# Small attention of a three-attention block: two heads per score bank, two slots per batch in place of four

**Profile.** How to read it: one execution, slowest core, us unless ns; L and a number is a source line. 1 busy time by engine, 2 the same in 40 slices (tenths; PEclk the granted TensorE clock), 3 DMA queues, 4 the chain that set the end, 5 groups by cost and what they waited for, 6 DMA issues and landing times.

```text
span 1142.5 us, 26103 instructions
## 1 busy us (share of the span) xinstructions
PE 1094.7 (96%) x9264; PEld 888.3 (78%) x9264; DVE 717.9 (63%) x1870; ACT 813.3 (71%) x2593; POOL 509.2 (45%) x585
## 2 busy tenths in 40 slices
PE   5999999999999999999999999999999999999887
PEld 4877888887778878877778878887778887777665
DVE  6777666666665666656676566765666575554542
ACT  6768777776577777867777677777778667676644
POOL 2334544545443454534454444544445344444523
PEclk9999999999899999999999999999999999899687
DMA  9210000000000000000000000000000000000000
GB/s 256 83 41 2 1 6 1 1 2 7 5 1 7 8 1 5 1 7 7 2 5 1 13 1 5 1 2 13 1 5 2 7 1 1 1 1 8 2 6 7
DMA packets 13558, 15.15 MB, mean 13 GB/s; under 512 B 3252, under 2 KB 11192, under 8 KB 13432
## 3 DMA queue, kind: packets, MB, share of 16 engines
q1 hardware_dynamic: 12776, 11.19, 3.7%
q10 hardware_dynamic: 656, 2.31, 0.7%
HBM read 12.18 MB, written 1.31 MB: 12 GB/s over the span
## 4 chain that ended last, share of the span: by engine, by line
PE 77%; ACT 11%; DVE 6%; issue 5%; DMA 1%; SPq 0%; POOL 0%; ACTq 0%; DVEq 0%
PE o_bank L1091 14%; PE s_bank L1048 14%; PE t_bank L1063 13%; PE pa L1001 10%; PE y_bank L1109 7%; ACT prob L549 5%; PE pb L1001 5%; ACT pT L563 3%; PE pa L1009 3%; DVE nmax L724 2%; PE pb L1177 2%; PE pb L1009 2%; PE pa L1189 1%; ACT qk_hi L575 1%; DVE qk_lo L793 1%
## 5 line engine op out<-in xcount | busy, mean ns | idle before, releaser
L462 POOL TENSOR_TENSOR prob<-prob,rinv 128x512 f32<-128x512 f32 (+2 forms) x448 | 429.8, 980 | 597.2 <-DVE rinv L732 597.2
L549 ACT ACTIVATE prob<-s_bank,nmax 128x256 f32<-128x256 f32 (+2 forms) x832 | 382.5, 472 | 251.5 <-DVE nmax L724 220.9
L724 DVE TENSOR_REDUCE nmax<-s_bank 128x2 f32<-128x512 f32 (+1 forms) x384 | 246.6, 684 | 152.3 <-PE s_bank L1048 151.3
L563 ACT ACTIVATE pT<-t_bank 128x512 f32<-128x512 f32 (+1 forms) x448 | 228.1, 571 | 31.6 <-PE t_bank L1063 30.9
L1063 PE MATMUL t_bank<-ident,prob 128*128 128x128 f32 (+2 forms) x1664 | 223.8, 277 | 0.6 <-ACT pT L563 0.6
L1063 PEld LDWEIGHTS t_bank<-ident,prob 128*128 128x128 f32 (+2 forms) x1664 | 192.1, 145 | 10.1 <-issue 6.8
L1091 PE MATMUL o_bank<-pT,val_buf 128*64 128x256 f32 x1280 | 174.3, 393 | 13.3 <-ACT pT L563 13.2
L549 ACT ACTIVATION_READ_ACCUMULATOR prob<-s_bank,nmax 128x1 f32 (+1 forms) x832 | 168.7, 203 | 0.0
L793 DVE TENSOR_TENSOR qk_lo<-pa,qk_hi 128x512 fp32r<-128x512 f32 x145 | 100.1, 691 | 55.8 <-ACT qk_hi L575 55.6
L732 DVE RECIPROCAL rinv<-rsum 128x2 f32<-128x2 f32 (+1 forms) x448 | 69.7, 161 | 102.9 <-ACT prob L549 100.0
L1091 PEld LDWEIGHTS o_bank<-pT,val_buf 128*64 128x64 f32 x1280 | 77.8, 136 | 65.1 <-ACT pT L563 25.2
(11 more groups left out here) (229 smaller groups left out, 1905.8 us busy)
## 6 DMA issues: line engine op xcount, KB each, us to landing
wo<-in_w_o SPq DMA_DIRECT2D x2, 800.0 KB, 14.3
xs<-in_x SPq DMA_DIRECT2D x8, 160.0 KB, 2.4
second_buf<-in_w_main ACTq DMA_DIRECT2D x2, 640.0 KB, 4.2
out<-o_sb SPq DMA_DIRECT2D x8, 160.0 KB, 1.9
second_buf<-in_w_ctx SPq DMA_DIRECT2D x1, 960.0 KB, 12.5
second_buf<-in_w_rem ACTq DMA_DIRECT2D x2, 480.0 KB, 5.5
ctx_in<-in_ctx SPq DMA_DIRECT2D x8, 96.0 KB, 2.1
wf<-in_w_f SPq DMA_DIRECT2D x1, 400.0 KB
```

Source lines behind the costliest of these rows:

```text
L462: pool.tensor_tensor(p, p, r, ALU.mult).then_inc(sems["norm_ready"], 1)
L549: last = act.activation(prob[0:min(q, P), i % RING, t * k:t * k + k], s_bank[i % 2][0:min(q, P), t * TOK:t * TOK + k], ACT.Exp, bias=nmax[ ...
L563: act.activation(pT[:, i % RINGT, :, 0:q], src, ACT.Copy).then_inc(sems["pT_ready"], 1)
L724: dve.tensor_reduce(nmax[:, i % RINGT, :], s_bank[i % 2][:, :].rearrange("p (t k) -> p t k", t=2)[:, :, 0:k], AX.X, ALU.max, negate=True). ...
```

**Old kernel.**

| what | before |
|---|---|
| median of three runs | 1141.9 us |
| profiled execution: its own time / its span | 1144.41 / 1142.5 us |
| granted TensorE clock, mean | 0.972 |
| PE busy (matmul), instructions | 1094.7 us (96%), x9264 |
| ACT busy | 813.3 us (71%), x2593 |
| DVE busy | 717.9 us (63%), x1870 |
| POOL busy | 509.2 us (45%), x585 |
| chain that ended last | PE 77%, ACT 11%, DVE 6%, issue 5% |

**Computes.**

```python
# x: (8, 256, 160), ctx: (8, 256, 96), all float32
# L0: 20 heads of 64
x = cross_attention(ln(x), ln(x), ...) + x         # "self"
x = cross_attention(ln(x), ctx, ...) + x           # "cross"
x = geglu_ff(ln(x), ...) + x                       # ff0..ff4, y2
# L1: 8 heads of 20
enc, ca = ctx[:, :252], ctx[:, 252:]
hs     = mha(x @ Wq, enc @ Wk, enc @ Wv)           # "enc": 256 queries, 252 keys
ca_q1  = einsum('btc,th->bch', ca, Wq_ca)          # 96 queries
# 256 rows are picked from these 96; the kernel computes 96 and expands at the end
ca_hs1 = mha(ca_q1, x, x)                          # "ca": 96 queries, 256 keys: the small attention
ca_hs2 = mha(ca_hs1 @ Wq, ca @ Wk_ca, ca @ Wv_ca)  # cq2, s2, p2T, c2T, c2w
out    = (hs + ca_hs2) @ Wout + b_out + x          # final
```

**Change tried.** A unit of the small attention now takes two heads, h and h+4 (one in each quad of heads), as the two tiles of one score bank, where it was one head. So four heads lie in the two score banks of a slot, and a batch takes two slots and one group in place of four slots and two groups. The number of matmuls, transposes and exponentials stays; maximum, reciprocal, scaling and the copy out of the transposes' bank are one instruction for two heads. The slot tables of all periods are laid anew (a steady period has 26 slots, was 28; the last has other "none" slots). ScalarE takes the q and k fills ahead of the early copies of the transposes (pt), and "final" does its hsT products before it waits for c2w.

```diff
...
 STEADY = [
     ("self", 0, ["v0+0 qk4+0 low2-2 pt+0", "qk5+0 ff0-2", "qk6+0 ff1-2", "qk7+0 ff2-2", "qk8+0 ff3-2", "qk9+0 ff4-2",
                  "v2_0-1 blocks-2", "k2_0-1 v2_1-1", "q2_0-1 y2-2", "v2_2-1 x3T-2"]),
-    ("ca", -2, ["k2_1-1 -", "q2_1-1 - sum1+0", "final-3 v2_3-1 var1+0 stats0+1 pt+0", "cq1T-1 v2p-2 var0+1"]),
-    ("cross", -1, ["q2T-2 v2_4-1 rows0+1 pt+0", "ln0T+1 q2_2-1 res0+1 pt+0", "k2_2-1 - low0+1", "q2_3-1 cq2-2",
-                   "k2_3-1 s2-2 outres-2", "q2_4-1 - s2exp-2", "k2_4-1 v1+1 s2norm-2 rows1+0", "ln1T+0 p2T-2 res1+0 pt+0",
+    ("ca", -2, ["k2_1-1 final-3 stats0+1", "q2_1-1 cq1T-1 var0+1 sum1+0"]),
+    ("cross", -1, ["q2T-2 v2_3-1 var1+0 pt+0", "q2_2-1 v2p-2 rows0+1 pt+0", "k2_2-1 ln0T+1 res0+1", "q2_3-1 cq2-2 low0+1",
+                   "k2_3-1 s2-2 outres-2", "q2_4-1 v2_4-1 s2exp-2", "k2_4-1 v1+1 s2norm-2 rows1+0", "ln1T+0 p2T-2 res1+0 pt+0",
                    "qk0+1 c2T-2 low1+0", "qk1+1 c2w-2"]),
...
     ("self", 0, ["qk2+0 v2p-2", "qk3+0 v1+0 outres-2 sum2-1 var2-1", "qk4+0 blocks-2 rows2-1", "qk5+0 ln2T-1 res2-1", "qk6+0 v2+0 low2-1",
                  "qk7+0 v3+0", "qk8+0 ff0-1", "qk9+0 ff1-1", "v4+0 ff2-1", "ctx+0 ff3-1"]),
-    ("ca", -2, ["q2T-2 ff4-1", "k2_0+0 v2_0+0 sum1+0 var1+0", "k2_1+0 v2_1+0 rows1+0 pt+0", "ln1T+0 - res1+0 pt+0"]),
-    ("enc", -2, ["v2_2+0 v2_3+0 low1+0", "q2_0+0 y2-1", "x3T-1 cq2-2", "q2_1+0 s2-2"]),
-    ("cross", 0, ["v2_4+0 keyT-1 s2exp-2", "q2_2+0 v2p-1 s2norm-2", "k2_2+0 p2T-2", "q2_3+0 c2T-2", "k2_3+0 c2w-2", "q2_4+0 q2T-1",
-                  "k2_4+0 final-2", "blocks-1 cq1T-1", "- - outres-1", "- -"]),
-    ("ca", -1, ["- -", "- - sum2+0 var2+0", "- - rows2+0 pt+0", "ln2T+0 cq1T+0 res2+0"]),
-    ("enc", -1, ["ff0+0 ff1+0", "ff2+0 cq2-1", "ff3+0 ff4+0", "s2-1 keyT+0 s2exp-1"]),
-    ("none", 0, ["- - s2norm-1", "p2T-1 y2+0", "c2T-1 x3T+0"]),
-    ("ca", 0, ["q2T+0 c2w-1", "v2p+0 -", "blocks+0 -", "final-1 -"]),
-    ("enc", 0, ["- -", "- - outres+0", "- cq2+0", "- s2+0"]),
-    ("none", 0, ["- - s2exp+0 s2norm+0", "p2T+0 -", "c2T+0 -", "c2w+0 -", "- final+0"]),
+    ("ca", -2, ["q2T-2 ff4-1", "k2_0+0 v2_0+0 sum1+0 var1+0"]),
+    ("enc", -2, ["k2_1+0 v2_1+0 rows1+0", "ln1T+0 v2_2+0 res1+0", "q2_0+0 y2-1 low1+0", "cq1T-1 x3T-1"]),
+    ("cross", 0, ["q2_1+0 v2_3+0", "q2_2+0 keyT-1", "k2_2+0 cq2-2", "q2_3+0 s2-2 s2exp-2", "k2_3+0 v2_4+0 s2norm-2", "q2_4+0 p2T-2",
+                  "k2_4+0 c2T-2", "c2w-2 v2p-1", "final-2 q2T-1", "blocks-1 - outres-1"]),
+    ("ca", -1, ["- -", "- - sum2+0 var2+0"]),
+    ("enc", -1, ["cq1T+0 - rows2+0", "ln2T+0 - res2+0", "ff0+0 ff1+0", "ff2+0 cq2-1"]),
+    ("none", 0, ["ff3+0 ff4+0", "s2-1 keyT+0 s2exp-1", "- - s2norm-1", "p2T-1 y2+0", "c2T-1 x3T+0"]),
+    ("ca", 0, ["q2T+0 c2w-1", "v2p+0 blocks+0"]),
+    ("enc", 0, ["final-1 -", "- cq2+0", "s2+0 - s2exp+0 s2norm+0 outres+0", "- p2T+0"]),
+    ("none", 0, ["c2T+0 -", "c2w+0 final+0"]),
...
+def unit_width(kind):
+    return 2 * CTX if kind == "ca" else TOK
...
@@ normalise (GpSimd)
-                if kind == "ca":
-                    p = prob[0:q, i % RING, 0:k]
-                    r = rinv[0:q, i % RINGT, 0:1].to_broadcast([q, k])
-                else:
...
+                p = prob[0:q, i % RING, 0:2 * k].rearrange("p (t k) -> p t k", t=2)
+                r = rinv[0:q, i % RINGT, :].rearrange("p (t o) -> p t o", o=1).to_broadcast([q, 2, k])
...
@@ take_pT (ScalarE)
-                src = t_bank[i % 2][:, 0:2 * q].rearrange("p (t q) -> p t q", t=2)
-                act.activation(pT[:, i % RINGT, :, 0:q], src, ACT.Copy).then_inc(sems["pT_ready"], 1)
+                width = unit_width(kind)
+                src = t_bank[i % 2][:, 0:2 * width].rearrange("p (c q) -> p c q", c=2)
+                act.activation(pT[:, i % RINGT, :, 0:width], src, ACT.Copy).then_inc(sems["pT_ready"], 1)
...
@@ the slot loop of ScalarE
                 for u in slot.units:
                     exps(u)
+                for bank_name, name, b in slot.fills:
+                    if name in QK_NAMES:
+                        take_fill(bank_name, name, b)
                 if slot.due("pt") is not None:
                     for u in SLOTS[i - 1].units:
                         take_pT(u)
                 for bank_name, name, b in slot.fills:
-                    take_fill(bank_name, name, b)
+                    if name not in QK_NAMES:
+                        take_fill(bank_name, name, b)
...
@@ scores (TensorE)
                     if kind == "ca":
-                        return [(cq1T[r, n // 4, :], x3T[r, n // 4, :])]
+                        return [(cq1T[r, :, :], x3T[r, :, :])]
...
-                for t in range(1 if kind == "ca" else TT):
+                for t in range(TT):
...
-                            q = qs if kind == "ca" else qs[:, t * P:(t + 1) * P]
+                            q, ks = (qs[:, t, :], ks[:, t, :]) if kind == "ca" else (qs[:, t * P:(t + 1) * P], ks)
...
@@ values (TensorE)
+                if kind == "ca":
+                    for t in range(2):
+                        for c in range(2):
+                            for i in members:
+                                h = UNITS[i][2]
+                                v = x3p[:, c, (h + 4 * t) * PADH:(h + 4 * t + 1) * PADH]
+                                last = pe.matmul(o_bank[PADH * h:PADH * (h + 1), t * CTX:(t + 1) * CTX], v,
+                                                 pT[:, i % RINGT, c, t * CTX:(t + 1) * CTX],
+                                                 start=(c == 0), stop=(c == 1), skip_group_check=True)
...
@@ final (TensorE)
+                    for t in range(TT):
+                        for g in range(QUADS):
+                            pe.matmul(bank_[:, t * DIM:(t + 1) * DIM], hsT[:, g, t * P:(t + 1) * P], woutp[:, g, :],
+                                      start=(t == 0 and g == 0), stop=False, skip_group_check=True)
                     wait_taken(pe, "c2w", b)
                     for t in range(TT):
-                        y = bank_[:, t * DIM:(t + 1) * DIM]
-                        for g in range(QUADS):
-                            pe.matmul(y, hsT[:, g, t * P:(t + 1) * P], woutp[:, g, :], start=(g == 0), stop=False)
-                        last = pe.matmul(y, ex[:, t * P:(t + 1) * P], c2w, start=False, stop=True)
+                        last = pe.matmul(bank_[:, t * DIM:(t + 1) * DIM], ex[:, t * P:(t + 1) * P], c2w, start=False, stop=True,
+                                         skip_group_check=True)
```

More of the change, by code:

```diff
@@ L62 @@
 FIRST = [
-    ("self", 0, ["qk2+0 v0+0 wk1+0", "qk3+0 v1+0 res0+0 wk1r+0 wv1+0", "qk4+0 ctx+0 wv1r+0", "qk5+0 - wctx0+0 wv1m+0", "qk6+0 v2+0 stats0+1 wctx1+0",
-                 "qk7+0 v3+0 var0+1 lq2+0", "qk8+0 qk9+0 rows0+1", "v4+0 ln0T+1 res0+1 wq20+0", "qk0+1 v0+1", "qk1+1 v1+1 wq21+0"]),
+    ("self", 0, ["qk2+0 v0+0 wk1+0", "qk3+0 v1+0 res0+0 wk1r+0", "qk4+0 ctx+0 wv1+0 wv1r+0", "qk5+0 - wctx0+0 wv1m+0",
+                 "qk6+0 v2+0 stats0+1 wctx1+0", "qk7+0 v3+0 var0+1 lq2+0", "qk8+0 qk9+0 rows0+1", "v4+0 ln0T+1 res0+1",
+                 "- v0+1 low0+1", "qk0+1 v1+1"]),
 ]
 SECOND = [
[L67 to L70, removed]
+    ("self", 0, ["qk1+0 v2+0 wq20-1", "qk2+0 v3+0 sum1-1", "qk3+0 v4+0 var1-1 wq21-1", "qk4+0 - rows1-1 lf1-1", "qk5+0 ln1T-1 res1-1",
+                 "qk6+0 v2_0-1 low1-1", "qk7+0 qk8+0 wf10-1", "qk9+0 k2_0-1 stats0+1 wsmall-1", "q2_0-1 v2_1-1 var0+1 wf11-1",
+                 "k2_1-1 v2_2-1 rows0+1"]),
+    ("cross", -1, ["q2_1-1 ln0T+1 res0+1", "q2_2-1 v2_3-1 low0+1 sum1+0", "k2_2-1 v2_4-1 var1+0", "q2_3-1 v0+1", "k2_3-1 -",
                    "q2_4-1 v1+1 rows1+0", "k2_4-1 cq1T-1 res1+0", "ln1T+0 v2+1", "qk0+1 ctx+0 low1+0", "qk1+1 v3+1"]),
@@ L78 @@
                    "q2T-2 ln0T+1 res0+1"]),
[2 rows of a table removed]
[2 rows of a table added]
 ]
 FOURTH = [
[L83 to L86, removed]
+    ("self", 0, ["qk3+0 s2-3 s2exp-3 pt+0", "qk4+0 ff0-2 s2norm-3", "qk5+0 ff1-2", "qk6+0 ff2-2", "qk7+0 ff3-2", "qk8+0 ff4-2",
+                 "qk9+0 v3+0", "k2_0-1 v4+0", "q2_0-1 y2-2", "p2T-3 x3T-2"]),
+    ("none", 0, ["c2T-3 v2_0-1"]),
+    ("ca", -2, ["k2_1-1 c2w-3 stats0+1", "q2_1-1 cq1T-1 var0+1 sum1+0"]),
+    ("none", 0, ["final-3 v2_1-1", "blocks-2 v2_2-1"]),
+    STEADY[2],
     STEADY[3],
@@ L163 @@
         Y_ORDER.append((slot.kind, slot.batch))
+QK_NAMES = [f"{kind}{c}" for kind in ("qk", "q2_", "k2_") for c in range(10)]
 FILLS = {"pa": [("qk0", 0)], "pb": [("ln0T", 0), ("qk1", 0)]}
@@ L455, in normalise @@
                 pool.wait_ge(sems["recip_ready"], i + 1)
-                if kind == "ca":
-                    p = prob[0:q, i % RING, 0:k]
-                    r = rinv[0:q, i % RINGT, 0:1].to_broadcast([q, k])
-                else:
-                    p = prob[:, i % RING, 0:2 * k].rearrange("p (t k) -> p t k", t=2)
-                    r = rinv[:, i % RINGT, :].rearrange("p (t o) -> p t o", o=1).to_broadcast([P, 2, k])
+                q = min(q, P)
```

(35 more changed lines are left out.)

**Estimate beforehand.** The prediction took TensorE to bound the kernel, with its idle time to win. From 1141.9 us it took off 5 us for the middle and 7 us for the end, giving 1130 us, range 1116 to 1143 us.

**Outcome.** Faster: a run takes 1.4% less time than it did.

The changed kernel takes 1124.78 us (median of 4 runs, 1124.41 to 1125.59), the kernel before 1141.86 us in the same comparison (1135.22 to 1142.85). The ratio is 0.986, with a 95% interval of 0.9826 to 0.9893: faster by 1.4%, 17.1 us. The profiled execution took 1124.48 us, with a span of 1122.6 us and a mean granted clock of 0.986 (0.972 before).

What follows compares the result with a forecast made beforehand.

Steps and rivals of the forecast that it cites:

- The change leaves TensorE's matmuls as they are, so only idle time can be won in the middle: Middle of the kernel: TensorE's matmuls stay as they are; only 2.2 us of idle time per steady 140 us are open.
- Half the idle time of the middle goes, about 1 us in 140 us, 5 us net: Middle: half of TensorE's idle time goes, 6 to 7 us, less what denser slots cost ScalarE, say 5 us net.
- The end gives 7 us, half of its 13.3 us of idle time, since the last period has five slots fewer: Last 97 us: half of 13.3 us idle time goes through vanished slots and a shorter final chain, 7 us.
- The final product's new order and the earlier p2T take 2 to 3 us out of the end of the chain: Very end: p2T sits in the last enc slot, final's hsT products don't wait for c2w; some 2 to 3 us.
- The way to the other side: ScalarE waits, some 2 us per steady period, longer low clock near end: about 1155 us; slower by over 1%: 0.12.

**Why the prediction was nearly right in size and half wrong in its reasons.**

The main cause of the 17.1 us is the granted clock of TensorE, worth about 12 us, and behind it come the steady periods with 6.9 us. Three measurements carry that.

First, the kernel before with 75 matmuls added in its idle gaps, behind a wait for the bank that they write, and nothing else changed, took 1127.03 us in place of 1140.8 us, while its mean clock rose from 0.976 to 0.998. The fillers add work, and what they take away is the falls of the clock: the steady periods, which had none, stayed at 134.50 us. So the falls cost this kernel some 13.8 us or more. Second, over 31 runs of the kernel before that stood beside the variants, the time followed the clock: 1132.5 us at 0.985, 1147.4 us at 0.968. A line through them has a slope of 0.81 us for each microsecond of full clock that was lost (1 less the mean clock, times the span). Their median loses 30.8 us, the changed kernel 15.7 us (0.986 in each of its four runs), so by this estimate the clock is worth about 15.1 x 0.81 = 12 us. Third, the three steady periods, which run at full clock in both kernels, got 6.9 us shorter. 12 and 6.9 make 19, against 17.9 us between the median of those 31 runs and the changed kernel; the line and the periods are good to a microsecond or two, and the idle time of the third and fourth periods grew by some 4 us.

Which part of the change raises the clock was tried for the last period's table. Put into the kernel that has the pairing alone it took off 9.6 us, and the changed kernel with the old last table took 1133.92 us, 9.1 us more than with the new. By the same line the clock is some 8 of the 9.6 us (the median run lost 31.0 us of full clock and then 21.1) and 7.5 of the 9.1 us (24.9 against 15.7). How the new table does it stays open. It doesn't have fewer or shorter gaps: from 850 us on the changed kernel has 14 idle gaps of TensorE of 0.6 us or more, the longest 2.42 us, and the kernel before 8, the longest 2.24 us. What is shorter is the low clock that follows them.

The Trainium skill, "TensorE: Matmul & The Clock Gate", section "Terms", puts the penalty of a throttled stretch at its length times one less the granted share. The runs show four fifths of that here. That some of the work would have waited for ScalarE at full clock would explain the rest; no run shows it.

Point by point:

*The change leaves TensorE's matmuls as they are, so only idle time can be won in the middle.* The number stayed, their time did not. Of the 2.37 us that a steady period lost, 0.98 us is busy time. The largest piece is the small attention's score products, which now run in two groups of 8 records and not in four of 4. The stretches of the ca slots, instructions that touch cq1T alone, kernel before and changed kernel:

```profile
507.12:521.30 14.18, 2.69 (x16) 0.98 (x16) 0.32 (x1) 1.00 0.04 13
```

```profile
503.56:515.00 11.44, 2.21 (x16) 1.14 (x16) 0.33 (x1) 1.00 0.06 17
```

The first figure behind the length of the stretch is TensorE's: 2.69 us, then 2.21 us, for 16 records each.

*Half the idle time of the middle goes, about 1 us in 140 us, 5 us net.* Mis-sized. It was 1.39 us in 134.5 us, nearly two thirds, and with the busy time the three steady periods alone gave 6.9 us. All that lies ahead of the last 558 matmuls, which is the middle as the sum had it, gave 11.3 us between the profiled spans. Nor does it come from where the prediction put it, the halved copies, maxima and scalings. With the pairing alone, in the tables of before, those are all halved, and the kernel took 1149.73 us against 1142.67 us: its steady period grew from 134.50 to 136.06 us. What pays is the new tables, in which fills stand beside the denser slots, and ScalarE's order, which the prediction did not weigh: with the copies ahead of the q and k fills again, the changed kernel took 1132.26 us, and its steady period 133.28 us in place of 132.13 us. So the new tables take the period from 136.06 to 133.28 us, and the order takes the other 1.15 us, nearly half of what a steady period gained in all. The order was tried in the new tables only, not in the old ones.

*The end gives 7 us, half of its 13.3 us of idle time, since the last period has five slots fewer.* This is the step that failed. The tables have seven slots fewer there, 55 in place of 62. The last 558 matmuls took 97.6 us before and 89.0 us after, but with 2.1 us more idle time, and the whole last period gave 9.8 us while its idle time rose from 18.4 to 22.3 us. Its time at half clock fell from 51.2 to 31.6 us, which is 9.8 us of lost clock, or 8 us by the line above. So the slots that went away have saved between nothing and 2 us beyond the clock. The prediction named the clock beside the idle time and then priced the idle time alone; that its 7 us came near the measured gain is luck.

*The final product's new order and the earlier p2T take 2 to 3 us out of the end of the chain.* The stretch from the last values to the end of the final product went from 7.6 to 5.3 us in the profiled executions. TensorE's three waits in it, 0.42, 0.51 and 0.48 us ahead of c2T, c2w and the final product, are gone; they make 1.4 us. The 0.48 us belongs to the final product's order: the wait is there again where that order was put back together with ScalarE's, and not where ScalarE's alone was. In the medians it doesn't show (1132.46 and 1132.26 us). The other two go with the new places of p2T and c2T ahead of the last values, which were not tried by themselves. The rest is the clock, which stood at half in different parts of the stretch: the final product itself took 3.5 us before and 2.0 us after.

The way to the other side (new waits on ScalarE in every steady period, and a longer low clock at the end, 1155 us) did not come for this kernel; its first half is what the pairing alone showed, with the clock as before. There the new waits were 1.7 us per steady period.

So the total of 1130 us was 5 us too high in the medians. The two profiled spans are 19.9 us apart where the sum had 12: 8.6 us at the end, where it had 7, and 11.3 us ahead of it, where it had 5. Of the 11.3 us the steady periods are 6.9, the first part of the last period 1.2, and all that lies before the first steady period 3.2. In that last part 13.6 us at half clock went away, and the third and fourth periods gave part of it back as 3.8 us of idle time. The sum priced the clock nowhere.

**What to carry to other kernels.**

Where the granted clock is under 1, add up the time at half clock before pricing anything else: here it was 64.8 us of 1142.5 us, and for most of it an idle gap of one to two microseconds stood in front. A layout that shifts such gaps is judged by the clock that it leaves, over several runs, and a few useless matmuls ahead of the waits tell directly what the gaps cost. Halving small instructions on engines that don't bound the kernel brought nothing by itself here; it made room that the schedule then had to use, and the order in which ScalarE serves two consumers was worth nearly as much.

**What the runs showed of the hardware.**

In most cases the clock fell behind gaps that are short. In the kernel before, TensorE was idle for 1.00 us before this product of the third period, after a stretch of 4 us in which it was busy for 3.82 us, and the granted clock then stood at half for 10.2 us:

```profile
301.13 1.12 PE L1048 MATMUL s_bank<-k2T,second_buf 20*128 20x252 f32 x8 [1.00 <-ACT prob L549]
```

```profile
296.00:300.00 4.00, 3.82 (x31) 2.96 (x30) 3.66 (x10) 2.22 (x10) 1.22 (x3) 1.00 0.10 25
300.00:304.00 4.00, 3.00 (x34) 2.17 (x32) 2.70 (x8) 2.66 (x13) 2.01 (x2) 0.92 0.00 0
304.00:308.00 4.00, 4.00 (x18) 2.85 (x17) 1.23 (x5) 3.07 (x11) 2.82 (x3) 0.50 0.00 0
308.00:312.00 4.00, 4.00 (x20) 3.84 (x19) 2.93 (x7) 2.48 (x10) 1.41 (x2) 0.50 0.00 0
```

During it TensorE was busy without a break, so the low clock does not end as soon as work is back. With ten filler records in that gap, the same place ran on at full clock:

```profile
298.44 1.31 PE L1002 MATMUL y_bank<-ident 128*128 128x128 f32 x10
299.68 1.12 PE L1058 MATMUL s_bank<-k2T,second_buf 20*128 20x252 f32 x8
```

The length of one gap does not tell whether a fall comes. At 979.2 us of the kernel before the clock fell for 10.2 us with no gap over 0.57 us near it, only three of 0.43, 0.57 and 0.39 us within 4 us:

```profile
975.97 0.67 PE L1048 MATMUL s_bank<-second_buf,cq1T 20*96 20x256 f32 x4 [0.43 <-ACT prob L549]
977.68 0.33 PE L1160 MATMUL pa<-ident,xn 128*128 128x128 f32 x1 [0.57 <-DVE qk_lo L793]
979.06 1.99 PE L1048 MATMUL s_bank<-k2T,second_buf 20*128 20x252 f32 x8 [0.39 <-ACT prob L549]
```

```profile
979.00:990.00 11.00, 10.94 (x62) 8.85 (x63) 4.62 (x14) 6.90 (x26) 5.43 (x7) 0.53 0.01 1
```

The kernel with fillers has a fall of 3.4 us, at 1094.4 us, while its records show TensorE busy without a break:

```profile
1090.00:1094.00 4.00, 4.00 (x39) 2.51 (x41) 2.03 (x10) 3.08 (x13) 2.24 (x4) 1.00 0.00 0
1094.00:1098.00 4.00, 4.00 (x32) 3.78 (x23) 1.45 (x6) 1.01 (x4) 1.30 (x3) 0.57 0.01 4
```

And gaps of 0.91 us in the steady periods of the kernel before brought none. The gap of 1.67 us ahead of the fourth period's final product stands in four traces: in the changed kernel no fall followed, with the old last table and with ScalarE's order put back 3.4 us at half clock, with both orders put back 17.1 us. What decides between these is not known from the runs.

The runs of the kernel before lie 16 us apart (1132.5 to 1148.5 us in 31 runs), and their time goes with their mean clock, 0.985 to 0.968. With fillers the four runs took 1126.8 to 1128.3 us. The changed kernel's four, 1124.4 to 1125.6 us, are as steady, though it has more gaps; why is not shown. The Trainium skill, "TensorE: Matmul & The Clock Gate", section "What's actually happening", says that the number of matmuls at the low clock with which a kernel starts changes from run to run of that kernel. These runs show such a change in the mean clock of the whole span; the traces, one per kernel, don't say where in the span it lies.
